# Audio tower block with routed experts: the last pooling group's odd tap moved from TensorE to VectorE, and the order of the third step rewritten

## The chip, the cores and the metric

The kernel runs on one core of one Trainium2 chip. The metric is the device time of one execution in microseconds (us). The engines are TensorE (PE; its weight loads are shown as PEld), VectorE (DVE), ScalarE (ACT), GpSimd (POOL) and SyncE (SP, whose DMA queue is SPq).

## What is computed

`x` is 32 x 256 x 64. A max-pool of window 2, a blur with three taps along time and a max-pool of window and stride 2 give `h` (32 x 128 x 64). Then come one causal attention and a mixture of eight experts with two chosen per position.

```python
h = _L0_tok_ref(x, L0_tok_blur_kernel)       # pool, blur [a, b, a], pool
h = h + _L0_attn_ref(_layernorm(h, axis=-1), L0_attn_Wq, ...)
h = h + _L0_ffn_ref(_layernorm(h, axis=-1), ...)

# inside _L0_ffn_ref
logits = jnp.einsum('bsd,de->bse', xn, Wr) + br
top_vals, top_idx = jax.lax.top_k(logits, K)             # K = 2 of E = 8
w = jax.nn.softmax(top_vals, axis=-1)
for e in range(E):
    h = jax.nn.gelu(jnp.einsum('bsd,dh->bsh', xn, W1[e]) + b1[e], approximate=False)
    y_e = jnp.einsum('bsh,hd->bsd', h, W2[e]) + b2[e]
    y = y + y_e * w_full[..., e, None]
```

## The kernel before

The 32 batches are 8 tiles of 4 batches (512 columns). Time lies on the partitions. All engines run lists written out by hand, in order, with semaphores between them; an instruction that waits holds everything behind it on its engine. Lines are those of the kernel before.

**Pooling and blur.** Five groups of batches, the last of 8 batches (group 4, tiles 6 and 7). `pool_pairs(g)` (VectorE, L584) makes `y_all`, the even and odd frames of the first pool. The blur of the even frames is `blur_even(g)` (TensorE) and, from group 2 on, the middle tap added by VectorE in `take_even(g)` (L589). The blur of the odd frames is two TensorE products, `blur_odd_first(g)` (L905) and `blur_odd_rest(g)` (L911, the middle tap). `pool_z(g)` (L598) takes the larger of both into `h_all`. `expert[0]` and `expert[1]`, the PSUM banks that the blur uses here, are later those of `down`.

**One tile's way.** Layer norm 1: `moments_1`, `variance_1` (VectorE), then `scale_1` on GpSimd (centred L344, the power -1/2 of `turn_spread_1` L338, xh L351). `turn_x1`, `project`, `score` (TensorE), `smallest` (VectorE, L633), `exps` (ScalarE, with a table load ahead of it), `turn_probs`, `take_probs`, `attend`. Then `residual`, `moments_2` (VectorE), `turn_spread_2` (GpSimd, the power, L358), `scale_2` (VectorE: xh L661, hi part, lo part `split2`), `turn_x2` (TensorE), `take_x2` (ScalarE), `logits` (TensorE). The routing on VectorE is `rank(r)` (L672 to L682, ends in `gap`), `choose(r)` (L686, L689) and `weigh(r)` (L695, L702), which needs ScalarE's `share_gap(r)` (tanh of `gap`, L486). `turn_w(r)` (TensorE, L1041) turns the weights, `take_w(r)` (VectorE, L709) copies them out, and `spread(r)` (SyncE) writes them to DRAM (L300) and reads them back spread over the partitions as `w_bc` in four transfers (L304), the first two for pairs 0 and 1.

**The experts.** `up(r, e)` (TensorE, L932 and L933) makes expert e's hidden layer of tile r in one of two banks, and waits until `gelu(r, e - 2)` (ScalarE, L482) has emptied that bank; for e = 0 and 1 that is the tile before's `gelu` 6 and 7. `down(d, q)` (L946) makes the pair q's output in `expert[q % 2]` and waits for the `combine` two pairs before it: `pe.wait_ge(yw_ready, PAIRS * d + q - 1)`, so `down(1, 0)` waits for `combine(0, 2)`. `combine(d, q)` (VectorE, L718) weighs it with `w_bc`. GpSimd adds the four pairs in `add_first`, `add_third`, `add_last` (L376, L381, L388), and `close(o)` (TensorE, L1052) turns the sum; it waits for `add_last(o)`.

**The order.** From k = 4 on, `step(k)` is the same list on every engine and holds tile k's attention, tile k - 2's `up` and tile k - 3's `down`. What comes ahead of `step(4)`, where the change lies, is a list of its own; `down(1, 0)` is TensorE's first piece of `step(4)`. In GpSimd's list `step(3)` stands there too: `scale_1(4)`, `turn_spread_2(2)`, a wait for `split2_ready` 3, `add_first(0)`, `add_third(0)`; `add_last(0)` is the first piece of its `step(4)`. In ScalarE's list `share_gap(0)` stands ahead of `gelu(0, 6)` and `gelu(0, 7)`, and those ahead of `exps(2)`.

Of the kernel before, what the change touches and what calls it, by code (L numbers as in the profile page):

```python
# [16 lines left out]
def audio_tower(nc, x, band, rows, attn, w1, w1_cols, w2, out, w_dram):  # L17
# [23 lines left out]
    with ExitStack() as ctx:  # L41
        ctx.enter_context(nc.allow_non_contiguous_dma(reason="biases of a few KiB, loaded once"))

        def sb(name, shape, dt=F32):
            return ctx.enter_context(nc.sbuf_tensor(name, shape, dt))

        def sem(name):
            return ctx.enter_context(nc.semaphore(name))
# [46 lines left out]

        x_sb = sb("x_sb", [P, 3, BATCH, C])
        y_all = sb("y_all", [P, 2, BATCH, C])
        z_even = [sb(f"z_even{i}", [P, 512]) for i in range(2)]
        h_all = sb("h_all", [P, BATCH, C])
        h2_all = sb("h2_all", [P, BATCH, C])  # L100
# [74 lines left out]
        y_ready = sem("y_ready")  # L175
        z_done = sem("z_done")
        z_even_ready = sem("z_even_ready")
        h_ready = sem("h_ready")
        stats1_ready = sem("stats1_ready")
        mom1_ready = sem("mom1_ready")  # L180
# [142 lines left out]
        def _(pool):  # L323
# [78 lines left out]
            scale_1(2)  # L402
            turn_spread_2(1)
            scale_1(3)
            for k in range(3, TILES):
                step(k)
            add_last(LAST - 3)
            turn_spread_2(LAST)
# [11 lines left out]
        def _(act):  # L420
# [49 lines left out]
            def take_u(p):  # L470
                act.wait_ge(u_done, p + 1)
                if p >= 1:
                    act.wait_ge(scores_done, p)
                nc.scalar.activation(ut[:], scores[:, 0, 0:2 * T], ACT.Copy).then_inc(u_ready, 1)
# [64 lines left out]
            gelu(1, 1)  # L539
            share_gap(1)  # L540
            take_u(3)
            for e in range(2, E):
                gelu(1, e)
            for k in range(4, TILES):
# [25 lines left out]
        def _(dve):  # L570
# [10 lines left out]
            def pool_pairs(g):  # L581
                lo, hi = GROUPS[g]
                dve.wait_ge(x_in[g], 16)
                V.tensor_tensor(y_all[:, :, lo:hi], x_sb[:, 0:2, lo:hi], x_sb[:, 1:3, lo:hi], ALU.max).then_inc(y_ready, 1)  # L584

            def take_even(g):
                lo, hi = GROUPS[g]
                dve.wait_ge(z_done, 2 * g + 1)
                V.scalar_tensor_tensor(out=z_even[g % 2][:], in0=y_all[:, 0, lo:hi].rearrange("p b c -> p (b c)"),  # L589
                                       scalar=taps_sb[:, 1:2], in1=BLUR_BANKS[g][0][:], op0=ALU.mult,  # L590
                                       op1=ALU.add).then_inc(z_even_ready, 1)

            def pool_z(g):
                lo, hi = GROUPS[g]
                width = (hi - lo) * C
                dve.wait_ge(z_done, 2 * g + 2)
                dve.wait_ge(z_even_ready, g + 1)
                V.tensor_tensor(h_all[:, lo:hi].rearrange("p b c -> p (b c)"), BLUR_BANKS[g][1][:, 0:width],  # L598
                                z_even[g % 2][:, 0:width], ALU.max).then_inc(h_ready, 1)

            def moments_1(n):
                dve.wait_ge(h_ready, GROUP_OF[n] + 1)
                for j in range(J):
                    last = V.bn_stats(stats1[:, j], h_all[:, J * n + j])
                last.then_inc(stats1_ready, 1)
                dve.wait_ge(stats1_ready, n + 1)
                if n >= 2:
                    dve.wait_ge(centred1_ready, n - 1)
                for j in range(J):
                    last = V.bn_aggr(mom1[:, j], stats1[:, j])  # L610
                last.then_inc(mom1_ready, 1)

            def variance_1(n):
                dve.wait_ge(mom1_ready, n + 1)
                if n >= 1:
                    dve.wait_ge(rstd1_ready, n)
                V.tensor_scalar(ve1[:], mom1[:, :, 1], EPS, None, ALU.add).then_inc(ve1_ready, 1)  # L617

            def take_v(p):
                dve.wait_ge(v_done, p + 1)  # L620
                if p >= 2:
                    dve.wait_ge(attn_done, p - 1)
                V.tensor_copy(v_sb[p % 2][:, :, 0:C].rearrange("p (s i) c -> p i s c", s=2),
                              scores[:, 1, 2 * T:4 * T].rearrange("p (i s c) -> p i s c", i=2, s=2)).then_inc(v_ready, 1)

            def smallest(p):
                dve.wait_ge(scores_done, p + 1)
                if p == 0:
                    dve.wait_ge(consts, 2)
                else:  # L630
                    dve.wait_ge(probs_ready, J * p)
                for j in TURN:
                    V.tensor_tensor_reduce(out=masked[:, j], in0=scores[:, j // 2, (j % 2) * T:(j % 2 + 1) * T], in1=mask[:],  # L633
                                           scale=1.0, scalar=BEYOND, op0=ALU.add, op1=ALU.min,
                                           accum_out=least[p % 2][:, j:j + 1]).then_inc(least_ready, 1)
# [34 lines left out]
            def rank(r):  # L670
                dve.wait_ge(lg_done, r + 1)
                V.tensor_tensor(lg_part[:], logits[:, :, 0:E], br_f[:].unsqueeze(1).to_broadcast([P, J, E]),  # L672
                                ALU.add).then_inc(lg_part_ready, 1)
                dve.wait_ge(lg_part_ready, r + 1)
                V.tensor_tensor(lg[:], logits[:, :, E:2 * E], lg_part[:], ALU.add).then_inc(lg_ready, 1)
                dve.wait_ge(lg_ready, r + 1)
                for j in range(J):
                    last = V.max(best[:, j], lg[:, j])
                last.then_inc(best_ready, 1)
                dve.wait_ge(best_ready, r + 1)  # L680
                V.tensor_tensor(gap[:, :, 0], best[:, :, 0], best[:, :, 1], ALU.subtract)
                V.tensor_tensor(gap[:, :, 1], best[:, :, 1], best[:, :, 0], ALU.subtract).then_inc(gap_ready, 1)  # L682

            def choose(r):
                for j in range(J):
                    last = V.max_index(which[:, j], best[:, j], lg[:, j])  # L686
                last.then_inc(which_ready, 1)
                dve.wait_ge(which_ready, r + 1)
                V.tensor_tensor(hot[:], iota[:].unsqueeze(1).unsqueeze(1).to_broadcast([P, J, 2, E]),  # L689
                                which[:, :, 0:2].unsqueeze(3).to_broadcast([P, J, 2, E]), ALU.is_equal).then_inc(hot_ready, 1)  # L690
# [132 lines left out]
            scale_2(1)  # L823
            moments_1(3)
            variance_1(3)
            rank(0)
            choose(0)
            weigh(0)
            pool_pairs(4)
            take_w(0)  # L830
            smallest(2)
            rank(1)
            take_even(4)
            pool_z(4)
            choose(1)
            moments_1(4)
            variance_1(4)
            take_v(3)
            residual(2)
            weigh(1)  # L840
            moments_2(2)
            combine(0, 0)
            combine(0, 1)
            take_w(1)
            scale_2(2)
            combine(0, 2)
            combine(0, 3)
            smallest(3)
# [30 lines left out]
        def _(pe):  # L879
# [20 lines left out]
            def blur_odd_first(g):  # L900
                lo, hi = GROUPS[g]
                width = (hi - lo) * C
                if g >= 2:
                    pe.wait_ge(h_ready, g)
                MM(BLUR_BANKS[g][1][:, 0:width], blur[:, 2], y_all[:, 0, lo:hi].rearrange("p b c -> p (b c)"), start=True, stop=False,  # L905
                   skip_group_check=True)

            def blur_odd_rest(g):
                lo, hi = GROUPS[g]
# [25 lines left out]
            def down(d, q):  # L935
                pe.wait_ge(g_ready, E * d + 2 * q + 2)
                if d == 0 and q == 0:
                    pe.wait_ge(h_ready, 5)
                    pe.wait_ge(w2_in, 16)
                if d == LAST and q >= 2:  # L940
                    pe.wait_ge(least_ready, J * TILES)
                    pe.wait_ge(v_ready, TILES)
                elif PAIRS * d + q >= 2:
                    pe.wait_ge(yw_ready, PAIRS * d + q - 1)
                for half in range(2):
                    last = MM(pair_bank(d, q)[half * C:(half + 1) * C], w2_sb[:, 2 * q + half], g_sb[d % 2][2 * q + half][:],  # L946
                              start=True, stop=True)
                last.then_inc(expert_done, 1)
# [202 lines left out]
            score(2)  # L1151
            logits(1)
            up(1, 0)
            turn_w(0)
            up(1, 1)
            blur_even(4)
            blur_odd_first(4)
            turn_x1(3)
            turn_probs(2)
            blur_odd_rest(4)  # L1160
            project(3)
            attend(2)
            down(0, 0)
# [1 line left out]
            up(1, 2)  # L1165
            up(1, 3)
            score(3)
            turn_w(1)
            up(1, 4)
            up(1, 5)  # L1170
            down(0, 2)
            down(0, 3)
            up(1, 6)
            up(1, 7)
            turn_x2(2)
            for k in range(4, TILES):
# [78 lines left out]
```

## Time and profile before

| | |
|---|---|
| median of 3 runs | 137.88 us (137.63 to 137.93) |
| the profiled execution | 137.85 us, span 136.1 us |
| PE busy | 128.6 us (95%), granted clock 1.000 |
| DVE busy | 105.9 us (78%) |
| ACT busy | 87.4 us (64%) |
| POOL busy | 57.4 us (42%) |
| PE's share of the chain that ended last | 74% (DVE 14%, POOL 4%, ACT 1%) |

The span is the time from the first to the last instruction; the execution is 1.75 us longer than it. Busy time is that of an engine's own instructions. The chain that ended last follows each piece of work back to what released it.

### The profile page before, as it was taken

To read this page: it belongs to the slowest core of one execution; us is meant where nothing else is said; L and a number is where in the kernel's file an instruction comes from. 1 tells how busy PE (TensorE), PEld (TensorE's weight loads), DVE (VectorE), ACT (ScalarE), POOL (GpSimd) and SP (SyncE) were. 2 spreads that over 40 slices of the span, in tenths; PEclk is the share of its full clock that TensorE was granted. 3 is DMA by queue.
4 is the path that set the end of the run, shared out by engine and by line. 5 is a ranking of instruction groups with operands and counts; after the bars stand their busy time and mean duration, and the time that the engine had idled before them with its cause. 6 is when DMAs were issued, how large, how long until landed. Compare 5 with 4: busy or idle time off the path is not lost.

```text
span 136.1 us, 2552 instructions
## 1 busy us (share of the span) xinstructions
PE 128.6 (95%) x664; PEld 76.2 (56%) x664; DVE 105.9 (78%) x532; ACT 87.4 (64%) x160; POOL 57.4 (42%) x64
## 2 busy tenths in 40 slices
PE   6997999799989999999999999999999799979992
PEld 2384665566737444865595558546754655343462
DVE  3269888999995997698899979895987778674571
ACT  4012473678769548985998699779977894815300
POOL 3002752062600639704971584265028306442770
PEclk9999999999999999999999999999999999999999
DMA  3999600000007501920761092139004900956702
GB/s 66 329 222 393 254 5 0 5 0 0 0 5 200 113 9 29 242 77 5 175 143 39 18 244 51 41 86 223 9 7 120 211 21 7 216 136 163 184 5 77
DMA packets 9166, 14.05 MB, mean 103 GB/s; under 512 B 960, under 2 KB 3520, under 8 KB 9152
## 3 DMA queue, kind: packets, MB, share of 16 engines
q1 hardware_dynamic: 8432, 13.12, 36.3%
q10 hardware_dynamic: 720, 0.77, 2.6%
q8 instruction: 6, 0.10, 0.3%
q14 instruction: 8, 0.07, 0.2%
HBM read 12.70 MB, written 1.18 MB: 102 GB/s over the span
## 4 chain that ended last, share of the span: by engine, by line
PE 74%; DVE 14%; issue 5%; POOL 4%; ACT 1%; DVEq 0%; POOLq 0%
PE expert L946 21%; PE hidden L932 12%; PE hidden L933 9%; PE mixed L1013 4%; PE turned L884 4%; PE mixed L1027 2%; PE turned L999 2%; PE scores L987 2%; PE turned L960 2%; PE scores L975 2%; PE scores L977 2%; POOL rstd L338 1%; PE turned L1052 1%; PE expert L895 1%; PE scores L946 1%
## 5 line engine op out<-in xcount | busy, mean ns | idle before, releaser
L482 ACT ACTIVATE g_sb<-hidden,b_f 128x512 f32<-128x512 f32 x64 | 40.6, 684 | 18.2 <-PE hidden L933 18.1
L946 PE MATMUL expert<-g_sb,w_b 128*64 128x512 f32 x120 | 30.4, 610 | 0.5 <-DVE yw L718 0.5
L932 PE MATMUL hidden<-x2t,w_hi 128*128 128x512 f32 x64 | 29.0, 454 | 0.3 <-ACT g_sb L482 0.2
L933 PE MATMUL hidden<-x2t,w_lo 128*128 128x512 f32 x64 | 25.2, 394 | 0.0
L718 DVE SCALAR_TENSOR_TENSOR yw<-expert,w_b,w_bc 128x512 f32<-128x512 f32 x30 | 21.9, 747 | 4.0 <-PE expert L946 3.2
L932 PEld LDWEIGHTS hidden<-x2t,w_hi 128*128 128x128 f32 x64 | 12.1, 189 | 14.6 <-issue 13.4
L358 POOL TENSOR_TENSOR rstd<-ve,minus_half 128x4 f32<-128x4 f32 x8 | 8.1, 1009 | 28.7 <-DVE ve L657 28.7
L376 POOL TENSOR_TENSOR y<-yw 128x512 f32<-128x512 f32 x8 | 10.3, 1291 | 10.2 <-DVE split L668 8.3
L338 POOL TENSOR_TENSOR rstd<-ve,minus_half 128x4 f32<-128x4 f32 x8 | 9.1, 1136 | 9.8 <-DVE ve L617 9.8
L933 PEld LDWEIGHTS hidden<-x2t,w_lo 128*128 128x128 f32 x64 | 12.1, 190 | 0.8
L946 PEld LDWEIGHTS expert<-g_sb,w_b 128*64 128x64 f32 x120 | 6.8, 135 | 10.2 <-issue 7.0
L381 POOL TENSOR_TENSOR y<-y,yw 128x512 f32<-128x512 f32 x8 | 10.2, 1277 | 3.6 <-DVE yw L718 2.7
L344 POOL TENSOR_TENSOR centred<-h_all,mom 128x256 f32<-128x256 f32 x7 | 4.3, 616 | 17.4 <-DVE mom L610 17.4
L442 ACT ACTIVATE probs<-masked,least 128x128 f32<-128x128 f32 x32 | 10.2, 391 | 1.8 <-DVE least L633 1.7
L388 POOL TENSOR_TENSOR y_sum<-y,yw 128x512 f32<-128x512 f32 x7 | 8.9, 1272 | 3.7 <-DVE yw L718 2.9
L442 ACT ACT_TABLE_LOAD x6 | 7.7, 1283 | 1.9 <-DVE least L633 1.8
L1013 PE MATMUL mixed<-v_sb,probs_t 128*128 128x65 f32 x64 | 8.2, 271 | 0.7 <-ACT probs_t L460 0.7
L1013 PEld LDWEIGHTS mixed<-v_sb,probs_t 128*128 128x128 f32 x64 | 7.8, 192 | 1.5 <-ACT probs_t L460 1.5
L584 DVE TENSOR_TENSOR y_all<-x_sb 128x1024 f32<-128x1024 f32 (+1 forms) x5 | 5.5, 1096 | 3.9 <-DMA x_sb<-in_x 3.9
L482 ACT ACT_TABLE_LOAD x6 | 7.7, 1283 | 0.1
L633 DVE CUSTOM_DVE_ANT_0 masked<-scores,mask 128x128 f32<-128x128 f32 x32 | 7.3, 284 | 0.4 <-PE scores L987 0.3
L1027 PEld LDWEIGHTS mixed<-wr_hl,x2t 128*128 128x128 f32 x32 | 4.2, 190 | 5.3 <-issue 4.5
(145 smaller groups left out, 226.5 us busy)
## 6 DMA issues: line engine op xcount, KB each, us to landing
w_bc<-w_dram SPq DMA_DIRECT2D x30, 256.0 KB, 4.6
x_sb<-in_x SPq DMA_DIRECT2D x3, 768.0 KB, 7.6
out<-h_all SPq DMA_DIRECT2D x7, 128.0 KB, 1.9
x_sb<-in_x SPq DMA_DIRECT2D x2, 384.0 KB, 5.0
w_bc<-w_dram ACTq DMA_DIRECT2D x2, 256.0 KB, 5.5
w_cols_sb<-in_w_cols SPq DMA_DIRECT2D x1, 260.0 KB, 9.9
w_b<-in_w SPq DMA_DIRECT2D x1, 258.0 KB, 9.5
w_sb<-in_w SPq DMA_DIRECT2D x1, 256.0 KB, 6.1
```

Of the source, the lines that this page charges most:

```text
L338: nc.gpsimd.tensor_tensor(rstd1[n % 2][:], ve1[:], minus_half[:], ALU.pow).then_inc(rstd1_ready, 1)
L358: nc.gpsimd.tensor_tensor(rstd2[:], ve2[:], minus_half[:], ALU.pow).then_inc(rstd2_ready, 1)
L376: nc.gpsimd.tensor_tensor(y01[:], yw[0][:], yw[1][:], ALU.add).then_inc(sum_step, 1)
L381: nc.gpsimd.tensor_tensor(y012[:], y01[:], yw[2][:], ALU.add).then_inc(sum_step, 1)
L388: nc.gpsimd.tensor_tensor(y_sum[:], y012[:], yw[3][:], ALU.add).then_inc(sum_step, 1)
L442: nc.scalar.activation(probs[:, j], masked[:, j], ACT.Exp, bias=least[t % 2][:, j:j + 1], scale=-1.0).then_inc(probs_ready, 1)
L482: nc.scalar.activation(g_sb[r % 2][e][:], hidden[e % 2][:], ACT.Gelu, bias=b1_f[:, e:e + 1]).then_inc(g_ready, 1)
L718: V.scalar_tensor_tensor(out=yw[q][:], in0=pair_bank(d, q), scalar=b2_sb[:, q:q + 1], in1=w_bc[d % 2][:, q], op0=ALU.add, op1=ALU.mult).th ...
L932: MM(hidden[e % 2][:], w1_hi[:, e], x2t[r % 2][:], start=True, stop=False)
L933: MM(hidden[e % 2][:], w1_lo[:, e], x2t[r % 2][:], start=False, stop=True).then_inc(hidden_done, 1)
L946: last = MM(pair_bank(d, q)[half * C:(half + 1) * C], w2_sb[:, 2 * q + half], g_sb[d % 2][2 * q + half][:], start=True, stop=True)
L1013: last = MM(mixed[:, j * T:j * T + C + 1], probs_t[:, j], v_sb[t % 2][:, j], start=True, stop=True)
```

## The change

Group 4's middle tap of the odd frames leaves TensorE: `blur_odd_rest(4)` goes, and VectorE's new `pool_z_last` adds that tap into `z_odd` and takes the larger in a second instruction. VectorE's `pool_pairs(4)` moves ahead of `rank(0)`, and `smallest(2)` ahead of `choose(0)`. In the third step `scale_2(2)` and both first `combine`s come ahead of `choose(1)`, `weigh(1)`, `take_w(1)`, and `moments_1(4)`, `variance_1(4)` come behind these; `take_v(3)` goes to ScalarE. TensorE's and GpSimd's lists follow: `turn_w(0)` and `turn_w(1)` stand later, and GpSimd takes `turn_spread_2(2)` ahead of `scale_1(4)`.

```diff
@@ GpSimd
             scale_1(3)
-            for k in range(3, TILES):
+            turn_spread_2(2)
+            scale_1(4)
+            pool.wait_ge(split2_ready, 3)
+            add_first(0)
+            add_third(0)
+            for k in range(4, TILES):
                 step(k)
@@ ScalarE
             take_u(3)
+            take_v(3)
             for e in range(2, E):
                 gelu(1, e)
@@ VectorE
+            def pool_z_last():
+                g = len(GROUPS) - 1
+                lo, hi = GROUPS[g]
+                dve.wait_ge(z_done, 2 * g + 2)
+                V.scalar_tensor_tensor(out=z_odd[:], in0=y_all[:, 1, lo:hi].rearrange("p b c -> p (b c)"),
+                                       scalar=taps_sb[:, 1:2], in1=BLUR_BANKS[g][1][:], op0=ALU.mult,
+                                       op1=ALU.add).then_inc(z_odd_ready, 1)
+                dve.wait_ge(z_odd_ready, 1)
+                dve.wait_ge(z_even_ready, g + 1)
+                V.tensor_tensor(h_all[:, lo:hi].rearrange("p b c -> p (b c)"), z_odd[:], z_even[g % 2][:],
+                                ALU.max).then_inc(h_ready, 1)
@@
             variance_1(3)
+            pool_pairs(4)
             rank(0)
+            smallest(2)
             choose(0)
             weigh(0)
-            pool_pairs(4)
             take_w(0)
-            smallest(2)
             rank(1)
             take_even(4)
-            pool_z(4)
-            choose(1)
-            moments_1(4)
-            variance_1(4)
-            take_v(3)
+            pool_z_last()
             residual(2)
-            weigh(1)
             moments_2(2)
             combine(0, 0)
             combine(0, 1)
+            scale_2(2)
+            choose(1)
+            weigh(1)
             take_w(1)
-            scale_2(2)
+            moments_1(4)
+            variance_1(4)
             combine(0, 2)
             combine(0, 3)
             smallest(3)
@@ TensorE: blur_odd_first(4) closes its product, down(0, 0) waits
                 if d == 0 and q == 0:
-                    pe.wait_ge(h_ready, 5)
+                    pe.wait_ge(z_even_ready, 5)
+                    pe.wait_ge(z_odd_ready, 1)
@@
             up(1, 0)
+            blur_even(4)
+            turn_x1(3)
+            up(1, 1)
             turn_w(0)
-            up(1, 1)
-            blur_even(4)
+            turn_probs(2)
             blur_odd_first(4)
-            turn_x1(3)
-            turn_probs(2)
-            blur_odd_rest(4)
             project(3)
             attend(2)
             down(0, 0)
             down(0, 1)
             up(1, 2)
             up(1, 3)
             score(3)
-            turn_w(1)
             up(1, 4)
             up(1, 5)
             down(0, 2)
             down(0, 3)
             up(1, 6)
+            turn_w(1)
             up(1, 7)
             turn_x2(2)
```

## Rows read from the trace of the kernel before

**Rows 1.** Busy time by stretch: span, then PE, PEld, DVE, ACT, POOL.

```profile
...
52.36:65.22 12.86, 12.86 (x75) 8.00 (x75) 10.47 (x58) 10.72 (x20) 6.58 (x7) 1.00 0.38 93
...
```

**Rows 2.** Timeline of PE: start us, us, line, shape, [idle before <- releaser].

```profile
...
36.54 0.48 PE L932 MATMUL hidden<-x2t,w_hi 128*128 128x512 f32 x1
...
38.26 1.12 PE L895 MATMUL expert<-y_all,blur 128*128 128x512 f32 x2 [0.30 <-DVE y_all L584]
39.22 1.02 PE L905 MATMUL expert<-y_all,blur 128*128 128x512 f32 x2
40.08 0.38 PE L968 MATMUL scores<-ident,xh 128*128 128x128 f32 x2
40.52 1.11 PE L999 MATMUL turned<-ident,probs 128*128 128x128 f32 x4
...
44.14 1.94 PE L946 MATMUL expert<-g_sb,w_b 128*64 128x512 f32 x8
...
47.78 0.28 PE L1041 MATMUL turned<-ident,w_sb 128*32 128x128 f32 x1
...
51.36 0.40 PE L932 MATMUL hidden<-x2t,w_hi 128*128 128x512 f32 x1
...
52.36 1.94 PE L946 MATMUL expert<-g_sb,w_b 128*64 128x512 f32 x8
...
57.30 0.52 PE L1052 MATMUL turned<-ident,y_sum 128*128 128x128 f32 x3
```

**Rows 3.** Timeline of ACT around the first tanh.

```profile
...
35.51 0.21 ACT L486 ACTIVATE tanh_gap<-gap 128x8 f32<-128x8 f32 x1 [0.32 <-DVE gap L682]
35.63 1.25 ACT L482 ACTIVATE g_sb<-hidden,b_f 128x512 f32<-128x512 f32 x2
```

**Rows 4.** Timeline of DVE, the pooling of group 2.

```profile
...
14.42 1.66 DVE L584 TENSOR_TENSOR y_all<-x_sb 128x1024 f32<-128x1024 f32 x1
```

**Rows 5.** Timeline of POOL beside it.

```profile
...
14.96 2.00 POOL L338 TENSOR_TENSOR rstd<-ve,minus_half 128x4 f32<-128x4 f32 x1
```

**Rows 6.** Timeline of DVE from the first ranking on.

```profile
...
34.38 0.18 DVE L672 TENSOR_TENSOR lg_part<-mixed,br_f 128x32 f32<-128x32 f32 x1
...
36.99 1.22 DVE L584 TENSOR_TENSOR y_all<-x_sb 128x1024 f32<-128x1024 f32 x1
...
43.14 0.08 DVE L686 MATCH_VALUE_LOAD which<-best,lg 128x8 f32 x1
...
43.95 0.60 DVE L604 BATCH_NORM_STATS2 stats<-h_all 128x6 f32<-128x64 f32 x4
...
45.08 0.42 DVE L623 COPY v_sb<-scores 128x256 f32<-128x256 f32 x1
...
49.24 0.27 DVE L709 TENSOR_SCALAR w_t<-turned 32x128 f32<-32x128 f32 x1
49.44 0.40 DVE L661 TENSOR_TENSOR xh<-h_all,rstd 128x256 f32<-128x256 f32 x1
...
50.55 1.40 DVE L718 SCALAR_TENSOR_TENSOR yw<-expert,w_b,w_bc 128x512 f32<-128x512 f32 x2
```

**Rows 7.** Timeline of POOL, tile 4's scaling and tile 0's sum.

```profile
...
45.04 0.62 POOL L344 TENSOR_TENSOR centred<-h_all,mom 128x256 f32<-128x256 f32 x1 [8.28 <-DVE mom L610]
...
46.76 0.61 POOL L351 TENSOR_TENSOR xh<-centred,rstd 128x256 f32<-128x256 f32 x1
...
50.71 1.30 POOL L376 TENSOR_TENSOR y<-yw 128x512 f32<-128x512 f32 x1 [1.65 <-DVE split L668]
...
53.57 1.27 POOL L388 TENSOR_TENSOR y_sum<-y,yw 128x512 f32<-128x512 f32 x1
```

**Rows 8.** Line L304, its first two issues, and their time to landing.

```profile
L304 SPq DMA_DIRECT2D w_bc<-w_dram x2: 598/626/655, 39.8 to 40.5; - x2
DMA to landing us min/median/max: 3.9/4.1/4.3
```

**Rows 9.** Line L300, all eight spills, their time to landing.

```profile
DMA to landing us min/median/max: 1.4/1.4/3.0
```

More of the change, by code:

```diff
@@ L97, in audio_tower @@
         y_all = sb("y_all", [P, 2, BATCH, C])
+        z_odd = sb("z_odd", [P, 512])
         z_even = [sb(f"z_even{i}", [P, 512]) for i in range(2)]
@@ L177, in audio_tower @@
         z_even_ready = sem("z_even_ready")
+        z_odd_ready = sem("z_odd_ready")
         h_ready = sem("h_ready")
@@ L904, in blur_odd_first @@
                     pe.wait_ge(h_ready, g)
-                MM(BLUR_BANKS[g][1][:, 0:width], blur[:, 2], y_all[:, 0, lo:hi].rearrange("p b c -> p (b c)"), start=True, stop=False,
-                   skip_group_check=True)
+                only = g == len(GROUPS) - 1
+                first = MM(BLUR_BANKS[g][1][:, 0:width], blur[:, 2], y_all[:, 0, lo:hi].rearrange("p b c -> p (b c)"), start=True,
+                           stop=only, skip_group_check=True)
+                if only:
+                    first.then_inc(z_done, 1)
             def blur_odd_rest(g):
```

## The prediction

> **What bounds the kernel now.** I read the page first (PE busy 95%, the clock at full speed everywhere), then the busy time by stretch: in the first full step, from `down(1, 0)` at 52.36 to the next tile's at 65.22, TensorE is busy 12.86 of 12.86 us [rows 1]; the next steps look alike. So nothing that the change does to the lists can shorten the steps, and nothing later absorbs a delay: the result is decided by how much later or earlier TensorE begins `down(1, 0)`, and by what the first step after it then lacks. Next I read the timelines of the four engines between 34 and 58 us. TensorE idles there for 0.30 us only, at `blur_even(4)` behind `pool_pairs(4)` [rows 2], and `turn_probs(2)` takes 0.95 us (40.52 to the next piece), stretched by the exponentials. The removed product costs as much as its twin `blur_odd_first(4)`, 39.22 to 40.08, 0.86 us [rows 2]. Those three are all that there is to gain: 0.86 + 0.30 + about 0.45 = 1.6 us.
>
> **`pool_pairs(4)` ahead of `rank(0)`: a new stall of TensorE at `up(1, 0)`.** It would start at 34.38, where `rank(0)` starts now [rows 6]. Alone it takes 1.22 us, with the next instruction 1.13 after its start [rows 6]. But at 34.35 GpSimd begins tile 3's scaling, and this has happened once before: the pooling of group 2, of the same shape, ran beside tile 1's scaling, lasted 1.66 us [rows 4], and GpSimd's power beside it lasted 2.00 [rows 5], where at 45.04 centring and power together took 1.72 [rows 7]. I take the slow case: 1.66 less the same overlap of 0.09 is 1.57, the quick one 1.13. `rank(0)` and with it `gap` come 1.57 later. ScalarE already waits for `gap` today (0.32 us idle, tanh at 35.51), and `gelu(0, 6)` and `gelu(0, 7)` stand behind that tanh at 35.63 [rows 3]. They move to 37.20; one of them lasts about 0.68 (the pair 1.25), so `gelu(0, 6)` ends at 37.9. `up(1, 0)` needs the bank that it empties, and starts at 38.0 and not at 36.54 [rows 2]. `logits(1)`, ahead of it, waits for `rank(0)` too, but less long.
>
> The Trainium skill has a rule for this clash (SBUF — State Buffer, Who interferes with whom): a VectorE instruction with two SBUF inputs contends with a GpSimd instruction that reads SBUF, as both use one shared read interface. The pooling has two SBUF inputs, and the 1.66 against 1.22 agrees. Without the rule this term would be 1.13 and the forecast 0.44 lower.
>
> **TensorE from there to `down(0, 0)`.** `up` 0.56, `blur_even(4)` 0.96 (38.26 to 39.22), `turn_x1(3)` 0.44, `up(1, 1)` 0.56: `turn_w(0)` at 40.5, done at 40.8 (0.28) [rows 2]. Its weights are ready: VectorE, after `rank(0)`, `smallest(2)`, `choose(0)`, `weigh(0)`, has them at about 39.1. Then VectorE's `take_w(0)` (0.27 [rows 6]) must be done before `turn_probs(2)` may write `turned`: 41.15. From 40.52 to `down(0, 0)` at 44.14 there are 3.62 us now [rows 2]; one product of 0.86 leaves that stretch and one of the same cost comes in, and the exponentials, ready at about 41.0, stretch `turn_probs(2)` no more: 3.62 - 0.45 = 3.17. So `down(0, 0)` starts at 44.3, against 44.14: the whole gain of the removed product is gone by then. VectorE's middle tap (0.75) follows that product at 42.5 and is done at 43.3, the maximum at 44.1, hidden under `project` and `attend`. `take_v(3)` on ScalarE is hidden under `down(0, 0)`; ScalarE idles later in the stretch.
>
> **`w_bc` comes later, without harm.** `take_w(0)` moves from 38.1 to 40.8, and the spill and the spreading with it, by 2.7. The second transfer, issued at 40.5, landed 4.3 later at 44.8 [rows 8]; it will land at 47.5. VectorE gets to `combine(0, 0)` at 44.4 + 2.1 = 46.5 (the 2.1 of `residual` and `moments_2` are what is left of 45.08 to 49.24 [rows 6] after a copy of 0.34, `weigh` 0.36 and two combinations at 0.66), and waits 1.0. Then 2 x 0.66, `scale_2(2)` 1.11 (49.44 to 50.55), `choose(1)` 0.81 (43.14 to 43.95) [rows 6] and `weigh(1)` 0.47: the weights are ready at 51.2.
>
> **The step that costs: `moments_1(4)` between `take_w(1)` and `combine(0, 2)`.** Call T the end of `up(1, 6)`. Now T is 51.36 [rows 2]; later it is 51.36 + 0.16 = 51.5, and there `turn_w(1)` stands. Behind it on TensorE are `up(1, 7)` and `turn_x2(2)`, 1.00 us (51.36 to 52.36), then `down(1, 0)`, which needs `combine(0, 2)`. VectorE can't begin `take_w(1)` before `turn_w(1)` is done: T + 0.28 + 0.04. After that 0.20 (49.24 to 49.44), then `moments_1(4)` and `variance_1(4)`, 1.13 (43.95 to 45.08), then the combination, 0.75 [rows 6]: T + 2.40. TensorE would be ready at T + 1.1 and starts at T + 2.45 = 53.95, against 52.36: 1.6 us late. This doesn't hang on `w_bc`: it holds wherever T is, as all of VectorE's pieces stand behind `turn_w(1)`. Now `combine(0, 2)` starts at 50.55, ahead of need.
>
> **The next late thing: GpSimd's sum of tile 0.** GpSimd now scales tile 4 at 45.04 and adds at 50.71 [rows 7]. Later `add_first(0)` stands behind `scale_1(4)`, and this behind `moments_1(4)`. Centring begins 1.09 after the statistics (43.95 to 45.04 [rows 6, 7]): T + 0.52 + 1.09 = T + 1.61. The last instruction of the scaling begins 1.72 later and takes about 0.6; two sums 2.86 (50.71 to 53.57), the third 1.27 [rows 7]: T + 8.05 = 59.55. `close(0)` waits for that third sum. It starts at 57.30 now [rows 2], and moved by 1.6 it would be due at 58.9. So it starts at 59.6 and adds 0.5 to 0.7. In all TensorE is 2.1 to 2.3 late there (the start at 57.30 overlaps its predecessor by some 0.15), and I take 2.15.
>
> After that GpSimd has time: it waits for `ve2` of tile 3, and VectorE waits for `logits(2)`. The delay goes unchanged through the full steps.
>
> **The sum**, against the profiled execution of 137.85 (the median is 137.88): + 1.6 (0.16 at `down(0, 0)`, 1.45 at `down(1, 0)`) + 0.55 at `close(0)` = 140.0.
>
> **Rivals.**
>
> Only the first of the two waits (GpSimd's chain is quicker than the rows say or `close(0)` has slack): 137.85 + 1.6 = 139.45, and with a pooling of 1.22 us 139.0.
>
> The spill is slow. One of eight took 3.0 us instead of 1.4 [rows 9]. Then `w_bc` lands at 49.1, the weights are ready at 52.8, T is 52.85: 1.4 more, 141.4.
>
> Faster: TensorE is the bound at 95% and its list sets the time. For that `combine(0, 2)` would have to be done before TensorE gets to `down(1, 0)`. Then 0.86 + 0.30 are saved: 136.7; with the stretched `turn_probs(2)` 136.2. It decides from T + 2.45 below 52.36, so T below 49.9, and with `close(0)` from T + 8.1 below 57.3, so T below 49.2: TensorE would need to be 2.3 us earlier than I count, more than the 1.6 that can be gained at all, unless VectorE's pieces behind `turn_w(1)` are not 2.1 us. Against it speaks every row of those pieces.
>
> No change: a stall of about one product (T about 50.3 and no wait at `close(0)`), 137.9.
>
> **Numbers.** Both waits, + 1.7 to + 2.7: 0.62. The first alone or both smaller, + 0.3 to + 1.7: 0.17. Slow spill or a further wait: 0.07. Faster by the rival: 0.09. Within 0.2% (0.28 us, about what a measurement of this kernel tells from nothing): 0.05. The range goes from the first wait alone with the quick pooling, 138.9, to 140.9, T 0.4 later than I count and the rest as it stands. Faster 0.09, same 0.05, slower 0.86.
>
> **What the next profile would show.** `pool_pairs(4)` at 34.4 for 1.66 us; tanh at 37.1 with an idle time before it of some 1.9 us; `up(1, 0)` at 38.0; `down(0, 0)` at 44.3, within 0.3 of before; VectorE waiting about 1 us for `w_bc` ahead of `combine(0, 0)`; TensorE idle for 1.3 us ahead of `down(1, 0)`, released by the combination; `close(0)` released by GpSimd's third sum; steps of 12.8 us from there. I am wrong if `combine(0, 2)` is done before `turn_x2(2)` ends, or if the full steps get shorter.

## The result, and the profile after

The changed kernel is slower. Against 137.75 us before (median of four), its four executions took 139.94, 139.98, 142.21 and 142.47 us, median 141.09. The ratio of 1.0162 (95% interval 1.0129 to 1.0194) compares only the executions in which TensorE had its full clock throughout, the first two; in the others the mean granted clock was 0.988 and 0.975. The profiled execution is the one of 139.94 us, span 138.2, 2.09 us longer than the profiled one before.

The lines have moved: L960 is now L984, L932 L955, L946 L970, L1041 L1065, L1052 L1076 on TensorE; L584 L592, L709 L730, L718 L739 on VectorE; L338 L340, L344 L346 on GpSimd. TensorE's timeline, answering to [rows 2]:

```profile
...
33.52 0.60 PE L984 MATMUL turned<-ident,split 128*128 128x128 f32 x4
...
36.08 0.58 PE L1051 MATMUL mixed<-wr_hl,x2t 128*128 128x16 f32 x4 [0.39 <-DVE lg L696]
37.58 0.47 PE L955 MATMUL hidden<-x2t,w_hi 128*128 128x512 f32 x1 [0.92 <-ACT g_sb L489]
...
39.12 0.47 PE L955 MATMUL hidden<-x2t,w_hi 128*128 128x512 f32 x1
...
39.66 0.27 PE L1065 MATMUL turned<-ident,w_sb 128*32 128x128 f32 x1
40.35 0.63 PE L1023 MATMUL turned<-ident,probs 128*128 128x128 f32 x4 [0.42 <-ACT probs L449]
...
43.49 1.94 PE L970 MATMUL expert<-g_sb,w_b 128*64 128x512 f32 x8
...
51.23 0.28 PE L1065 MATMUL turned<-ident,w_sb 128*32 128x128 f32 x1 [0.36 <-DVE w_sb L723]
51.33 0.47 PE L955 MATMUL hidden<-x2t,w_hi 128*128 128x512 f32 x1
...
53.77 1.94 PE L970 MATMUL expert<-g_sb,w_b 128*64 128x512 f32 x8 [1.17 <-DVE yw L739]
...
59.28 0.65 PE L1076 MATMUL turned<-ident,y_sum 128*128 128x128 f32 x4 [0.46 <-POOL y_sum L390]
...
```

The idle times in brackets are the reading: 0.92 us ahead of `up(1, 0)`, 0.36 ahead of `turn_w(1)`, 1.17 ahead of `down(1, 0)`, 0.46 ahead of `close(0)`, and a smaller one of 0.39 ahead of `logits(1)`; before, there was one of 0.30 [rows 2]. The 0.42 ahead of `turn_probs(2)` and the 0.47 us of the piece itself (40.35 to 40.82) stand beside the 0.95 us that it took before. ScalarE's timeline, answering to [rows 3]:

```profile
...
36.65 0.21 ACT L493 ACTIVATE tanh_gap<-gap 128x8 f32<-128x8 f32 x1 [1.89 <-DVE gap L703]
36.76 1.25 ACT L489 ACTIVATE g_sb<-hidden,b_f 128x512 f32<-128x512 f32 x2
...
```

VectorE's, answering to [rows 6]:

```profile
...
33.94 1.66 DVE L592 TENSOR_TENSOR y_all<-x_sb 128x1024 f32<-128x1024 f32 x1
...
39.97 0.28 DVE L730 TENSOR_SCALAR w_t<-turned 32x128 f32<-32x128 f32 x1 [1.11 <-PE turned L1065]
...
47.24 1.41 DVE L739 SCALAR_TENSOR_TENSOR yw<-expert,w_b,w_bc 128x512 f32<-128x512 f32 x2 [1.30 <-DMA w_bc<-w_dram]
...
50.36 0.23 DVE L710 TENSOR_TENSOR hot<-iota,which 128x64 f32<-128x64 f32 x1
...
50.95 0.21 DVE L723 TENSOR_TENSOR w_sb<-hot_w 128x32 f32<-128x32 f32 x1
51.55 0.28 DVE L730 TENSOR_SCALAR w_t<-turned 32x128 f32<-32x128 f32 x1 [0.38 <-PE turned L1065]
51.75 0.58 DVE L625 BATCH_NORM_STATS2 stats<-h_all 128x6 f32<-128x64 f32 x4
...
52.87 1.41 DVE L739 SCALAR_TENSOR_TENSOR yw<-expert,w_b,w_bc 128x512 f32<-128x512 f32 x2
...
```

GpSimd's, answering to [rows 5, 7]:

```profile
...
34.48 1.99 POOL L340 TENSOR_TENSOR rstd<-ve,minus_half 128x4 f32<-128x4 f32 x1
...
52.83 0.61 POOL L346 TENSOR_TENSOR centred<-h_all,mom 128x256 f32<-128x256 f32 x1 [5.80 <-DVE mom L631]
...
57.96 1.26 POOL L390 TENSOR_TENSOR y_sum<-y,yw 128x512 f32<-128x512 f32 x1
...
```

And the busy time by stretch (columns as in [rows 1]), up to `down(1, 0)`, then the first full step, then the rest:

```profile
...
33.52:53.77 20.25, 17.00 (x93) 9.90 (x91) 16.32 (x87) 13.65 (x27) 5.12 (x6) 1.00 0.23 55
53.77:67.20 13.43, 12.97 (x74) 8.01 (x74) 12.54 (x63) 9.80 (x18) 9.43 (x10) 1.00 0.37 90
67.20:138.20 71.00, 66.74 (x358) 38.74 (x357) 53.28 (x260) 48.37 (x85) 32.81 (x30) 1.00 0.43 104
...
```

**One measure for all kernels.** The first 34 us vary from execution to execution (`turn_x2(1)`, which the change doesn't touch, starts at 33.96 before and at 33.52 after, and between 33.48 and 34.28 in the other profiles). So I count from the start of `turn_x2(1)`, in one profiled execution of each kernel, to TensorE's later pieces. Each number is the difference of two starts in a timeline.

| from `turn_x2(1)` to | before | after | difference |
|---|---|---|---|
| `up(1, 0)` | 2.58 | 4.06 | + 1.48 |
| `down(0, 0)` | 10.18 | 9.97 | - 0.21 |
| `down(1, 0)` | 18.40 | 20.25 | + 1.85 |
| `close(0)` | 23.34 | 25.76 | + 2.42 |
| `down(2, 0)` | 31.25 | 33.68 | + 2.43 |

So the change costs 2.4 us by `down(2, 0)`. In the stretches above, TensorE is busy 17.00 of 20.25 us up to `down(1, 0)`, and the first full step takes 13.43 instead of 12.86 [rows 1], as it holds the wait at `close(0)`. Nothing is given back, and the profiled total of + 2.09 is the 2.43, less 0.44 by which this execution's first 34 us were shorter, with about 0.1 more at the end.

### The profile page after: what moved, and what is told of

Its sections match the earlier page's. It is cut to its first block, busy times and chain, and to the rows that moved or that the text cites. A ratio compares the mean times of both kernels' runs of the same rounds, so it can differ in the third digit from the quotient of the medians.

```text
span 138.2 us, 2550 instructions
## 1 busy us (share of the span) xinstructions
PE 127.3 (92%) x662; PEld 75.6 (55%) x662; DVE 108.1 (78%) x532; ACT 87.7 (63%) x161; POOL 58.2 (42%) x64
## 4 chain that ended last, share of the span: by engine, by line
PE 52%; POOL 3%; DVE 2%; ACT 1%; issue 1%; POOLq 0%; DVEq 0%
PE expert L970 16%; PE hidden L955 10%; PE hidden L956 7%; PE mixed L1037 3%; PE mixed L1051 2%; PE scores L1011 2%; PE turned L984 2%; PE turned L1076 1%; PE turned L1023 1%; PE scores L970 1%; PE scores L999 1%; PE mixed L1076 1%; PE scores L1001 1%; POOL y L383 1%; POOL y_sum L390 1%; POOL y L378 1%
## 5 line engine op out<-in xcount | busy, mean ns | idle before, releaser
L970 PE MATMUL expert<-g_sb,w_b 128*64 128x512 f32 x120 | 30.4, 609 | 1.6 <-DVE yw L739 1.6
L955 PE MATMUL hidden<-x2t,w_hi 128*128 128x512 f32 x64 | 29.1, 455 | 1.2 <-ACT g_sb L489 1.1
L739 DVE SCALAR_TENSOR_TENSOR yw<-expert,w_b,w_bc 128x512 f32<-128x512 f32 x30 | 21.9, 746 | 4.7 <-PE expert L970 3.2
L360 POOL TENSOR_TENSOR rstd<-ve,minus_half 128x4 f32<-128x4 f32 x8 | 8.1, 1009 | 35.1 <-DVE ve L678 35.1
L955 PEld LDWEIGHTS hidden<-x2t,w_hi 128*128 128x128 f32 x64 | 12.1, 189 | 15.7 <-issue 14.4
L340 POOL TENSOR_TENSOR rstd<-ve,minus_half 128x4 f32<-128x4 f32 x8 | 10.1, 1259 | 8.7 <-DVE ve L638 8.7
L970 PEld LDWEIGHTS expert<-g_sb,w_b 128*64 128x64 f32 x120 | 6.9, 135 | 11.5 <-issue 7.2
L346 POOL TENSOR_TENSOR centred<-h_all,mom 128x256 f32<-128x256 f32 x7 | 4.3, 617 | 14.9 <-DVE mom L631 14.9
L592 DVE TENSOR_TENSOR y_all<-x_sb 128x1024 f32<-128x1024 f32 (+1 forms) x5 | 6.1, 1212 | 3.9 <-DMA x_sb<-in_x 3.9
```

What stands on the lines that cost most here:

```text
L340: nc.gpsimd.tensor_tensor(rstd1[n % 2][:], ve1[:], minus_half[:], ALU.pow).then_inc(rstd1_ready, 1)
L360: nc.gpsimd.tensor_tensor(rstd2[:], ve2[:], minus_half[:], ALU.pow).then_inc(rstd2_ready, 1)
L739: V.scalar_tensor_tensor(out=yw[q][:], in0=pair_bank(d, q), scalar=b2_sb[:, q:q + 1], in1=w_bc[d % 2][:, q], op0=ALU.add, op1=ALU.mult).th ...
L955: MM(hidden[e % 2][:], w1_hi[:, e], x2t[r % 2][:], start=True, stop=False)
```

## The experiments

Each ran beside the kernel before, and the ratios are against that. They take in all executions, those with a fallen clock too. "Distance" is that from `turn_x2(1)` to `down(2, 0)` (31.25 before, 33.68 in the changed kernel).

**a2_pairs_behind_rank: the first place undone.**

```diff
             variance_1(3)
-            pool_pairs(4)
             rank(0)
+            pool_pairs(4)
             smallest(2)
```

> The changed kernel with rank(0) ahead of pool_pairs(4) again, smallest(2) still ahead of choose(0). Theory 1 (the pooling ahead of the ranking costs through tanh and gelu(0, 6)): tanh at 35.1, up(1, 0) at about 36.2 instead of 37.6, turn_probs(2) some 0.85 us earlier (then held by the exponentials), w_bc lands 0.8 earlier, the two late waits unchanged: about 139.05 us. Theory 2 (all is decided behind turn_w(1), the loss at up(1, 0) is made good by the product that is gone): 139.9 us.

Measured 138.89 us (median of 6, 138.66 to 139.48), ratio 1.0073 (1.0039 to 1.0107). `up(1, 0)` is back at 2.57, `down(1, 0)` at 19.15, the distance 32.59: 1.1 us less than in the changed kernel. The place of the pooling costs 1.1 us, and in none of the six was the mean clock under 0.995.

**c2_no_clash: the pooling without GpSimd beside it.**

```diff
+            pool.wait_ge(y_ready, 5)
             scale_1(3)
```

> The changed kernel with GpSimd's scale_1(3) waiting until pool_pairs(4) is done, so that the two don't run side by side. Theory 1 (the pooling takes 1.66 instead of 1.22 us because GpSimd reads SBUF at the same time): the pooling takes 1.22, up(1, 0) starts 0.44 us earlier and the time is 0.3 to 0.4 us shorter, 139.6 us; xh of tile 3 comes 1.2 us later, still ahead of turn_x1(3). Theory 2 (it takes 1.66 for another reason, as its place behind variance_1(3)): it stays at 1.66 and the time at 139.95 us or a little more.

Measured 139.59 us (139.45 to 140.05), ratio 1.0116 (1.0092 to 1.0139). VectorE's and GpSimd's rows of this kernel:

```profile
...
34.35 1.22 DVE L593 TENSOR_TENSOR y_all<-x_sb 128x1024 f32<-128x1024 f32 x1
...
```

```profile
...
35.65 0.62 POOL L346 TENSOR_TENSOR centred<-h_all,mom 128x256 f32<-128x256 f32 x1 [3.81 <-DVE y_all L593]
36.23 1.01 POOL L340 TENSOR_TENSOR rstd<-ve,minus_half 128x4 f32<-128x4 f32 x1
...
```

With GpSimd held back the same pooling takes 1.22 us, not 1.66, and the power takes 1.01, not 1.99. `up(1, 0)` is 0.45 earlier (3.61), the distance 33.39. The clash is real and costs 0.3 us here. The Trainium skill's rule (SBUF — State Buffer, Who interferes with whom), that a VectorE instruction with two SBUF inputs contends with GpSimd's reads, agrees.

**b2_weights_early: is it w_bc that holds turn_w(1)?**

```diff
             moments_2(2)
+            choose(1)
+            weigh(1)
             combine(0, 0)
             combine(0, 1)
             scale_2(2)
-            choose(1)
-            weigh(1)
             take_w(1)
```

> The changed kernel with choose(1) and weigh(1) moved ahead of combine(0, 0), into the 1.30 us in which VectorE waits for w_bc; moments_1(4) stays between take_w(1) and combine(0, 2). Theory 1 (w_bc, 2 us later than before, makes the weights late, TensorE idles 0.36 us ahead of turn_w(1), and everything behind it keeps its distance to turn_w(1)): 0.4 to 0.5 us less, 139.45 us, with the idle times ahead of down(1, 0) and close(0) as they were. Theory 2 (nothing hangs on turn_w(1)'s time): 139.95 us.

Measured 139.77 us (four executions, 139.42 to 140.78, the longest at a mean clock of 0.982), ratio 1.0123 (1.0066 to 1.018). TensorE's rows:

```profile
...
51.24 0.27 PE L1065 MATMUL turned<-ident,w_sb 128*32 128x128 f32 x1
...
53.77 1.94 PE L970 MATMUL expert<-g_sb,w_b 128*64 128x512 f32 x8 [1.16 <-DVE yw L739]
...
```

The idle time ahead of `turn_w(1)` is gone, that ahead of `down(1, 0)` is unchanged (1.16), the distance is 33.13: 0.55 less. So the late `w_bc` did cost, through `choose(1)` and `weigh(1)` behind the combinations.

**b1_tap_back: what the removed product is worth in the new order.**

```diff
+            blur_odd_rest(4)          # TensorE, behind blur_odd_first(4)
-            pool_z_last()             # VectorE
+            pool_z(4)
```

With it `down(0, 0)` waits for the maximum (`h_ready` 5) again, as in the kernel before.

> The changed kernel with group 4's middle tap back on TensorE: blur_odd_rest(4) right behind blur_odd_first(4), pool_z(4) on VectorE, all lists otherwise in the order of the changed kernel. Theory 1 (in the changed order turn_w(1) waits for weights that hang on w_bc, so TensorE has 0.5 us of time to spare ahead of it): of the 0.86 us of the product only about 0.35 shows, 140.3 us. Theory 2 (TensorE is the bound up to turn_w(1)): 140.8 us.

Measured 140.81 us (four executions, 140.19 to 141.68; three at a clock of 1.0: 140.19, 140.71, 140.9), ratio 1.0209 (1.0165 to 1.0253). The times alone don't tell 140.3 from 140.8. The profile does: distance 34.00, 0.32 more than in the changed kernel, with no idle time ahead of `turn_w(1)`. A product of 0.86 us shows as 0.32; the rest filled time in which TensorE waited.

**a4_tap_only: the tap alone, everything else as before.** The edit is `pool_z_last` and the removed `blur_odd_rest(4)` in the lists of before.

> The kernel before with only the tap moved to VectorE: blur_odd_rest(4) gone, pool_z_last in place of pool_z(4), all lists otherwise in the order of before. Theory 1 (TensorE is the bound ahead of down(1, 0), the product is worth its own time): 0.86 us less, 137.0 us. Theory 2 (something else ends last in this stretch, w_bc for combine(0, 0) or the exponentials): within 0.3 us of the kernel before.

Measured 137.2 us (median of 10, 137.01 to 137.84), ratio 0.9949 (0.9919 to 0.998): faster than the kernel before by 0.65. TensorE's rows (`project(3)`, `down(0, 0)`, `down(1, 0)`), then ScalarE's row for the x1t that `project(3)` reads:

```profile
...
41.34 0.70 PE L993 MATMUL scores<-x1t,wuv 128*128 128x256 f32 x2
...
43.25 1.94 PE L964 MATMUL expert<-g_sb,w_b 128*64 128x512 f32 x8
...
51.47 1.94 PE L964 MATMUL expert<-g_sb,w_b 128*64 128x512 f32 x8
...
```

```profile
...
40.83 0.45 ACT L456 ACTIVATE x1t<-scores,one 128x256 f32<-128x256 f32 x1
...
```

The distance is 30.71, 0.54 less, not 0.86: `project(3)` now follows `turn_probs(2)` directly and starts at 41.34, when ScalarE's x1t is done (40.83 + 0.45), a wait that the product had covered.

**a1_moments_early: the third step's pieces moved into the wait for w_bc.**

```diff
             moments_2(2)
+            moments_1(4)
+            variance_1(4)
             combine(0, 0)
...
             take_w(1)
-            moments_1(4)
-            variance_1(4)
             combine(0, 2)
```

> The changed kernel with moments_1(4) and variance_1(4) moved into the time in which VectorE waits for w_bc, between moments_2(2) and combine(0, 0). Theory 1 (the two pieces between take_w(1) and combine(0, 2), and GpSimd's scaling behind them, are what costs): down(1, 0) starts 1.2 us earlier, TensorE's idle 1.17 us ahead of it and 0.46 us ahead of close(0) go, time about 138.2 us. Theory 2 (TensorE idles there because w_bc and with it the weights come late, the pieces are only in its shadow): T stays and at most 0.4 us are won, 139.6 us.

Measured 140.56 us (four executions: 139.49 and 139.93 at a clock of 1.0, 141.19 and 141.4 at 0.988), ratio 1.0204 (1.0128 to 1.028). The expectation of 138.2 failed, and Theory 2's 139.6 is what the full-clock executions show. VectorE's rows, GpSimd's beside them, and TensorE's `turn_w(1)`:

```profile
...
49.37 0.59 DVE L687 CAST split<-xh 128x256 fp32r<-128x256 f32 x1
...
51.01 0.84 DVE L710 TENSOR_TENSOR hot<-iota,which 128x64 f32<-128x64 f32 x1
...
```

```profile
...
49.06 0.75 POOL L353 TENSOR_TENSOR xh<-centred,rstd 128x256 f32<-128x256 f32 x1
50.49 1.27 POOL L378 TENSOR_TENSOR y<-yw 128x512 f32<-128x512 f32 x1 [0.69 <-DVE split L689]
...
```

```profile
...
52.49 0.28 PE L1065 MATMUL turned<-ident,w_sb 128*32 128x128 f32 x1 [1.27 <-DVE w_sb L723]
...
```

As meant, the idle times ahead of `down(1, 0)` and `close(0)` are gone. But GpSimd's scaling and its first sum now run while VectorE does `scale_2(2)` and `choose(1)`: the cast lasts 0.59 instead of 0.29, `hot` 0.84 instead of 0.23, the weights come 0.9 later, and TensorE idles 1.27 us ahead of `turn_w(1)`. The distance is 33.36, 0.32 less. One wait had taken the place of another.

**a3_first_sum_early: GpSimd's sum ahead of tile 4's scaling.**

```diff
             turn_spread_2(2)
-            scale_1(4)
             pool.wait_ge(split2_ready, 3)
             add_first(0)
+            scale_1(4)
             add_third(0)
```

> The changed kernel with GpSimd's add_first(0) ahead of scale_1(4) instead of behind it. Theory 1 (close(0) waits for GpSimd's third sum because all three stand behind tile 4's scaling): that sum is done 1.3 us earlier, TensorE's idle 0.46 us ahead of close(0) goes, 139.4 us. Theory 2 (close(0) had slack, or the steps give the 0.46 back): 139.9 us.

Measured 142.52 us (four executions, 141.73 to 142.98, mean clocks 0.975 to 0.988), ratio 1.0317 (1.0267 to 1.0367). Neither theory had this. TensorE's rows, GpSimd's third sum, then the busy time of two stretches (granted clock is the third number from the end):

```profile
...
38.31 1.64 PE L915 MATMUL expert<-y_all,blur 128*128 128x512 f32 x2
...
53.34 0.28 PE L1065 MATMUL turned<-ident,w_sb 128*32 128x128 f32 x1 [0.94 <-DVE w_sb L723]
...
55.88 3.49 PE L970 MATMUL expert<-g_sb,w_b 128*64 128x512 f32 x8 [1.16 <-DVE yw L739]
...
62.38 0.63 PE L1076 MATMUL turned<-ident,y_sum 128*128 128x128 f32 x4
...
```

```profile
...
58.66 1.27 POOL L390 TENSOR_TENSOR y_sum<-y,yw 128x512 f32<-128x512 f32 x1
...
```

```profile
...
38.30:41.40 3.10, 3.10 (x8) 1.31 (x6) 0.61 (x3) 2.84 (x6) 0.00 (x0) 0.54 0.00 0
55.80:59.40 3.60, 3.52 (x9) 0.95 (x9) 2.33 (x17) 2.56 (x5) 3.33 (x4) 0.55 0.73 167
...
```

GpSimd's third sum is done 6.6 us after `turn_w(1)` starts (59.93 less 53.34), where it was 8.0 in the changed kernel (59.22 less 51.23), and `close(0)` doesn't wait any more. The earlier sum is what Theory 1 said. That the wait is gone isn't shown by this profile alone, as the slower products below bring TensorE late to `close(0)` as well: the next experiment's profile, of the unchanged order with such slow products, has no wait there either. But `add_first(0)` now runs beside `choose(1)`, `hot` takes 0.85 us again, and the idle time ahead of `turn_w(1)` grows to 0.94. And behind two of the idle times TensorE's granted clock is 0.54 and 0.55 of full in the two stretches shown, close to its lower level of 1.2 GHz (full is 2.4): the eight products of `down(1, 0)` and `down(1, 1)` take 3.49 us, not 1.94.

**c3_changed_again: how often does the clock fall?** The changed kernel once more, unchanged.

> The changed kernel again, in more executions and beside the next one. Theory 1 (its idle times let the granted clock fall in a share of its executions): some executions near 140 us at a clock of 1.0, some 1.5 to 2.5 us longer with a mean clock of 0.975 to 0.99. Theory 2 (the two long executions of the first measurement were chance): all near 140 us.

Six executions: 139.84 and 140.02 us at a mean clock of 1.0, and 140.88, 141.26, 141.74, 141.88 at 0.983 to 0.988; ratio over all six 1.0198 (1.0153 to 1.0242). With the first four, six of ten executions of the changed kernel had a fall. This profile has one, and shows its place:

```profile
...
38.34 0.47 PE L955 MATMUL hidden<-x2t,w_hi 128*128 128x512 f32 x1 [0.92 <-ACT g_sb L489]
...
52.12 0.28 PE L1065 MATMUL turned<-ident,w_sb 128*32 128x128 f32 x1 [0.49 <-DVE w_sb L723]
...
54.66 3.38 PE L970 MATMUL expert<-g_sb,w_b 128*64 128x512 f32 x8 [1.17 <-DVE yw L739]
...
```

```profile
...
54.60:58.60 4.00, 3.94 (x12) 1.38 (x12) 2.31 (x17) 2.56 (x5) 3.72 (x4) 0.57 0.77 182
...
```

Up to `down(1, 0)` it is nearly the profile of 139.94 us again: idle times of 0.92 and 1.17, and 0.49 instead of 0.36 ahead of `turn_w(1)`. Then the clock is 0.57 in the stretch shown, and the products take 3.38 us, 1.44 more than at full clock.

**b3_filled and c4_first_filled: is it the idling?** In both, products that nothing reads stand in idle times of TensorE.

```diff
             logits(1)
+            keep_warm(4)             # both kernels, into turned
             up(1, 0)
...
             turn_x2(2)
+            pe.wait_ge(h2_ready, 3)
+            keep_warm(5, mixed)      # b3_filled only
```

> The changed kernel with TensorE's two longest idle times filled with products that nothing reads: four of 128x512 in bf16 into turned ahead of up(1, 0), five into mixed ahead of down(1, 0). Theory 1 (where the granted clock falls behind those idle times, it is the idling that lets it fall): the shortest executions stay at 139.95 us, and none shows a mean granted clock under 0.99 or a time near 142 us. Theory 2 (the clock falls whatever TensorE did before): as many executions at 0.975 to 0.988 as the changed kernel has, two in four.

> The changed kernel with only the first idle time filled, four bf16 products of 128x512 ahead of up(1, 0). Theory 1 (the clock falls behind the idle time ahead of up(1, 0), and the later one at down(1, 0) is too far from it to add to it): as with both filled, no mean clock under 0.99, about 140.0 us. Theory 2 (either idle time lets it fall): some executions at 0.985 to 0.99 with the products of down(1, 0) at half speed.

b3_filled: 140.18 us (139.83 to 140.64), ratio 1.0134 (1.0102 to 1.0166), mean clock 0.998 or above in all four. c4_first_filled: 140.3 us (six executions, 139.71 to 141.42), ratio 1.0155 (1.013 to 1.0181); one of six, at 141.42, had a clock of 0.987, and in its profile `down(1, 0)` and `down(1, 1)` take 3.63 us. b3_filled's rows, then c4_first_filled's:

```profile
...
36.84 1.04 PE L904 MATMUL turned<-warm 128*128 128x512 bf16 x4
...
52.84 1.24 PE L904 MATMUL mixed<-warm 128*128 128x512 bf16 x5
54.17 1.94 PE L970 MATMUL expert<-g_sb,w_b 128*64 128x512 f32 x8
...
```

```profile
...
54.10 3.63 PE L970 MATMUL expert<-g_sb,w_b 128*64 128x512 f32 x8 [1.16 <-DVE yw L739]
...
```

In b3_filled `down(1, 0)` follows 1.24 us of such products and runs at full speed, and starts no earlier (20.32). In c4_first_filled the clock fell at `down(1, 0)` although the first idle time was filled, as Theory 2 of c4_first_filled said; with both filled it didn't in four. With four and six executions the shares are rough: zero of four against six of ten could still be chance.

Taken together the runs say more, if a mean clock under 0.99 counts as a fall. All kernels whose profile has both the 0.4 us of idling ahead of `logits(1)` and the 0.92 ahead of `up(1, 0)`, unfilled, fell often: 17 of 33 executions (the changed kernel, a1, a3, b1, b2 and b4). Those that lack one of the two or have the second filled fell once in 22 (a2, c2, b3, c4), though a2, c2 and c4 keep the whole 1.16 to 1.17 us ahead of `down(1, 0)`. And b4_weights_and_moments, below, fell in three of seven with no idle time at `down(1, 0)`. So how often the clock falls goes with the idling ahead of `up(1, 0)`, while the place of the fall is `down(1, 0)` in the profiles of c3 and c4, and both places in a3's. This grouping was made after the runs, and how the two hang together stays open.

**b4_weights_and_moments and c1_all_moved: all places mended.** b4 has the order `moments_2(2)`, `choose(1)`, `weigh(1)`, `combine(0, 0)`, `combine(0, 1)`, `scale_2(2)`, `moments_1(4)`, `variance_1(4)`, `take_w(1)`, `combine(0, 2)` and GpSimd's edit of a3_first_sum_early. c1 adds the edit of a2_pairs_behind_rank.

> The changed kernel with choose(1), weigh(1) ahead of combine(0, 0), with moments_1(4), variance_1(4) behind scale_2(2) and ahead of take_w(1), in the time in which VectorE waits for turn_w(1), and with GpSimd's add_first(0) ahead of scale_1(4). Theory 1 (the loss of the change is where these pieces stand): down(1, 0) follows turn_x2(2) without a wait, 1.7 us earlier than in the changed kernel, and close(0) waits no more: 137.6 us, no worse than the kernel before. Theory 2 (VectorE has too much to do in this stretch wherever the pieces stand, or clashes with GpSimd make it so): at least 138.8 us.

> The changed kernel with rank(0) ahead of pool_pairs(4) again, choose(1) and weigh(1) ahead of combine(0, 0), moments_1(4) and variance_1(4) behind scale_2(2), and GpSimd's add_first(0) ahead of scale_1(4). Theory 1 (the change lost through four places and each can be mended apart): the 0.9 us of the first place come on top of the gain of the other three, about 137.4 us, 0.4 us below the kernel before. Theory 2 (they hide one another): no better than the last three alone, 138.4 us.

b4: 138.76 us (seven executions; four from 138.29 to 138.76 at a mean clock of 0.995 or above, three from 139.6 to 140.11 at 0.983 to 0.988), ratio 1.0078 (1.0035 to 1.0122), distance 31.84, 1.84 less than the changed kernel. Its `down(1, 0)`:

```profile
...
52.35 1.94 PE L970 MATMUL expert<-g_sb,w_b 128*64 128x512 f32 x8
...
```

`down(1, 0)` and `close(0)` wait no more, and 0.36 is lost in the step behind (13.20 instead of 12.85 from `down(1, 0)` to `down(2, 0)`), where ScalarE's `gelu` is late once by 0.28. The four at full clock lie within 0.6 us of the kernel before, whose median beside them was 138.25 us. The result stands between the two theories.

c1: 137.53 us (median of 12, 137.06 to 138.6), ratio 0.9962 (0.9943 to 0.998), distance 30.89. The gains of a2 and b4 nearly add up (1.09 and 1.84; measured 2.79), as Theory 1 had it, in none of the twelve was the mean clock under 0.994, and the order so mended is a little faster than the kernel before, by 0.5 us. The tap alone (a4_tap_only, 0.9949) does as well with none of it; the intervals overlap.

## Why the prediction was right, and where it missed

**The time.** Predicted 140.0, measured 139.98 at full clock (1.0162 x 137.75). Its parts, by the measure above:

| step | predicted | measured |
|---|---|---|
| `up(1, 0)` later | 1.46 | 1.48 |
| `down(0, 0)` | + 0.16 | - 0.21 |
| `turn_x2(2)` done to `down(1, 0)`, idle | 1.3 | 1.17 |
| `down(1, 0)` | + 1.6 | + 1.85 |
| `close(0)` | + 2.15 | + 2.42 |
| full steps | unchanged | 12.85, unchanged |

**The pooling, the tanh and `up(1, 0)`.** Right to 0.02 us, the 1.66 us of the clash included; a2 and c2 show both causes.

**TensorE up to `down(0, 0)`.** Mis-sized by 0.37: I gave `turn_x1(3)` the 0.44 us that it took between waits, and it takes 0.14 (38.98 to 39.12) when another product follows at once; `blur_even(4)` took 0.86.

**"`w_bc` comes later, without harm."** This step failed. The wait of VectorE for `w_bc` was seen (1.30 us, predicted 1.0), but I had the weights ready 0.3 us ahead of TensorE. They were 0.5 late instead: `w_sb` starts at 50.95 and `turn_w(1)` at 51.23, where without a wait it would follow 0.24 behind the product that starts at 50.47, at 50.71 (the 0.36 of the bracket is that, less the product's own tail). TensorE had come 0.37 earlier than I counted. The rest of the miss is in two terms that were too small. From `take_w(0)` to `combine(0, 0)` are 7.3 us (39.97 to 47.24), not 6.7, chiefly because the second transfer took 4.7 us to land, not 4.3 (L306, its first two issues, answering to [rows 8]):

```profile
L306 SPq DMA_DIRECT2D w_bc<-w_dram x2: 598/626/655, 41.7 to 42.4; - x2
DMA to landing us min/median/max: 3.7/4.2/4.7
```

And from there to the finished weights are 3.9 us (47.24 to 51.16), not 3.7. b2 gives the price of the wait, 0.55 us. It and the error of 0.37 above partly cancelled: `turn_w(1)` came 0.15 later than predicted, and `down(1, 0)`, with 0.09 more behind it, 0.25.

**The pieces behind `turn_w(1)`.** From T, the start of `turn_w(1)` at 51.23, to `down(1, 0)` are 2.54 us; the chain of VectorE's pieces said 2.45. Here the prediction said "it holds wherever T is", and b2 and c2 bear that out: T moves, and the 1.16 to 1.17 us of idling stay. a1 adds what the prediction lacked: the pieces can't be taken from there into just any gap.

**GpSimd's sum.** `close(0)` at T + 8.05, predicted T + 8.1. The idle time of 0.46 is released by the third sum, as forecast. In a3 that sum ends 1.4 us earlier against `turn_w(1)`, and b4, which has the same edit among others, shows the wait gone at full clock.

**The total** came out to 0.06 in the profile (139.94) because the cost, 0.27 larger than predicted at `close(0)`, and 0.1 more at the end met a head that was 0.44 shorter by chance. The agreement in the total is better than the working deserves.

**What the prediction didn't see at all** is the clock. It took the full clock for given, from a page on which it was full everywhere, and made TensorE idle in four places. In six of ten executions the granted clock then fell, and they took 140.88 to 142.47 us, five of them above the stated range. The first measurement's median, 141.09, lies above it too.

The rivals: no change, and only the first wait, are refuted by the distance (+ 2.43) and by the 0.46 ahead of `close(0)`. The faster one (TensorE as the bound) is refuted by the idle times, and its 0.86 us of product are worth 0.32 in the changed order and 0.54 in the old one. The slow spill did not occur in the profile: it would have made the 7.3 us from `take_w(0)` to `combine(0, 0)` 8.3.

## What to carry to other kernels

An engine at 95% doesn't gain from work taken off it if the list's new order makes it wait for the engine that took the work: look up, for each moved piece, the one instruction behind it that the bound engine waits for, and add up the chain from the last point at which the two meet. Try the parts of a change apart: here the tap alone wins 0.65 us, and the reordering that came with it loses 3.0 (distance 33.68 against 30.71). And count what idling does to the clock as well as its own length.

## What the runs showed of the hardware

Behind idle times of 0.9 to 1.2 us in a stretch with several of them, TensorE's granted clock fell in some executions and not in others of the same kernel: products that take 1.94 us took 3.38 to 3.63, and the mean clock over the stretches shown was 0.54 to 0.57. With products in the idle times it stayed at 0.998 or above in four executions, and with 0.89 us ahead of `up(1, 0)` and 1.17 ahead of `down(1, 0)`, but no idle time ahead of `logits(1)` (c2_no_clash), in six. What decides it isn't shown.

VectorE and GpSimd slow each other in more cases than the one that the prediction used: `hot`, 0.23 us alone, took 0.84 and 0.85 beside GpSimd's sum of two 128x512 tiles, and a cast 0.59 instead of 0.29 beside its scaling.
